# Between the two stages: two tiles loaded early with their last two heads picked by TensorE, a second buffer of transposed rows, and the last results copied in halves

## The edit

Heads 62 and 63 (`LATE = 2`) of the first two tiles no longer come from `x1` in DRAM. Ahead of time, at head 30, their places in `x1` are filled with the unprocessed rows of `x`; the two tiles are loaded once heads 0 to 61 are stored, and transposed as they are, tile 0 before the masked copy of head 63. After the masked copies TensorE multiplies the rows of heads 62 and 63 in SBUF by a 128 x 4 selection of the batches, and VectorE copies the result over those two heads' columns of `plain`. `plain` has two buffers. In the last tiles (`rest_of_tiles`) the result is copied as two halves of 512 columns, the first after `half_done`, and the table's values for the store are read before the copy.

The diff, cut to its core:

```diff
+LATE = 2
-        plain = place("plain", [L], F32)
+        plain = [place(f"plain{i}", [L], F32) for i in range(BUFS)]
+        early = place("early", [2 * BUFS], F32)
+        late_ps = turned_ps[:, 0, 0:CH * 2 * BUFS * LATE].rearrange("p (c s h) -> p c s h", c=CH, h=LATE)
@@ scalar
+            def fill_x1(h):
+                act.dma_start(x1_rows(h), x[:, h, :].rearrange("b (q l) -> b q l", q=4)).then_inc(x1_filled, 16)
...
-                    if h >= 1:
+                    if 1 <= h < H - LATE + 1:
                         store_x1(h - 1)
+                    if h == FILL_AT:
+                        for late in range(H - LATE, H):
+                            fill_x1(late)
...
-                store_x1(H - 1)
...
+                def copy_halves(pair, t, s):
+                    act.wait_ge(out_stored[s], (pair + 1) * 32)
+                    act.wait_ge(half_done, t + 1 + FREE)
+                    nc.scalar.copy(res[s][:, 0:HALF], prod_ps[:, s, 0:HALF]).then_inc(half_copied, 1)
+                    act.wait_ge(tile_done, t + 1 + FREE)
+                    nc.scalar.copy(res[s][:, HALF:L], prod_ps[:, s, HALF:L]).then_inc(out_copied, 1)
...
+                for s in range(XBUFS):
+                    act.wait_ge(x_stored[s], 16 * len(range(s, H - LATE, XBUFS)))
+                act.wait_ge(x1_filled, 16 * LATE)
+                for t in range(BUFS):
+                    load_batches(first[t], t)
+                for t in range(BUFS):
+                    act.wait_ge(tile_loaded[t], 32)
+                for h in range(H - LATE, H):
+                    store_x1(h)
+                for t in range(BUFS):
+                    tile_parts(t, t)
                 for s in range(XBUFS):
                     act.wait_ge(x_stored[s], 16 * len(range(s, H, XBUFS)))
                 for t in range(BUFS):
-                    load_batches(first[t], t)
-                for t in range(BUFS):
-                    tile_parts(t, t)
                     load_tile(t + BUFS, t)
...
                 def rest_of_tiles(t):
-                        copy_result(t // BUFS, t, s)
+                        places = places_of(t)
+                        copy_halves(t // BUFS, t, s)
+                        act.wait_ge(half_copied, t - (SURE - CHUNK) + 1)
...
-                        store_result(t, s)
+                        store_result(t, s, places)
@@ vector
             def copy_rows():
+                link(V.tensor_copy(early[:, :], picked[:, 0:2 * BUFS]))
...
+            def turn_early(t):
+                dve.wait_ge(tile_loaded[t], 32)
+                link(V.transpose(plain[t][:, :].rearrange("p (c o r) -> p o c r", c=CH, r=32),
+                                 xn[t][:, :].rearrange("p (o r c) -> p o c r", c=CH, r=32)))
+            def add_late(t):
+                V.tensor_copy(plain[t][:, :].rearrange("p (c e h) -> p c e h", c=CH, h=H)[:, :, :, H - LATE:H],
+                              late_ps[:, :, 2 * t:2 * t + 2, :]).then_inc(tile_turned, 1)
...
+                turn_early(0)
                 filtered(H - 1, width)
...
             dve.wait_ge(x1_done, H)
+            dve.wait_ge(late_turned, 1)
+            add_late(0)
+            turn_early(1)
+            add_late(1)
...
             def tile_turn(pair, t, s):
-                if not isinstance(t, int) or t:
-                    dve.wait_ge(tile_low, t)
-                V.transpose(plain[:, :]...
+                if not isinstance(t, int):
+                    dve.wait_ge(tile_low, t - 1)
+                V.transpose(plain[s][:, :]...
...
-            tile_turn(0, 0, 0)
-            tile_turn(0, 1, 1)
@@ tensor
+                for i, h in enumerate(range(H - LATE, H)):
+                    pe.wait_ge(x1_done, h + 1)
+                    for c in range(CH):
+                        ins = T.matmul(late_ps[:, c, :, i], x_in[h % XBUFS][:, c::CH], early[:, :], start=True, stop=True,
+                                       skip_group_check=True)
+                ins.then_inc(late_turned, 1)
```

More of the change, by code:

```diff
@@ L197, in cond_resid_kernel @@
         t_low = sem("t_low")
+        late_turned = sem("late_turned")
+        x1_filled = sem("x1_filled")
         conv_done = sem("conv_done")
@@ L211, in cond_resid_kernel @@
         tile_done = sem("tile_done")
+        half_copied = sem("half_copied")
         out_copied = sem("out_copied")
@@ L226, in cond_resid_kernel @@
         SPLIT = 6
+        FILL_AT = 30
         def g_buf(g):
@@ L379, in tile_rest @@
                 high, low = (u_split[s][:, i, :, :].rearrange("p c b -> p (c b)") for i in range(2))
-                nc.gpsimd.tensor_tensor(low, plain[:, :], high, ALU.subtract).then_inc(tile_low, 1)
+                nc.gpsimd.tensor_tensor(low, plain[s][:, :], high, ALU.subtract).then_inc(tile_low, 1)
             with pool.Fori(0, SURE // BUFS) as pair:
@@ L444, in rows_high, with x1_rows @@
                                turned_ps[:, h % BUFS, :]).then_inc(u_high, 1)
+            def x1_rows(h):
+                c, t = h % 32, h // 32
+                return x1.rearrange("b q (c t) l -> b q c t l", t=2)[:, :, c, t, :]
+            def fill_x1(h):
+                act.dma_start(x1_rows(h), x[:, h, :].rearrange("b (q l) -> b q l", q=4)).then_inc(x1_filled, 16)
             def store_x1(h):
                 act.wait_ge(x1_done, h + 1)
-                c, t = h % 32, h // 32
-                dst = x1.rearrange("b q (c t) l -> b q c t l", t=2)[:, :, c, t, :]
-                act.dma_start(dst, x_in[h % XBUFS][:, :].rearrange("b (q l) -> b q l", q=4)
+                act.dma_start(x1_rows(h), x_in[h % XBUFS][:, :].rearrange("b (q l) -> b q l", q=4)
                               ).then_inc(x_stored[h % XBUFS], 16)
@@ L506, in tile_parts @@
                     act.wait_ge(tile_done, t - BUFS + 1 + FREE)
-                    nc.scalar.copy(u_split[s][:, 0, :, :].rearrange("p c b -> p (c b)"), plain[:, :]
+                    nc.scalar.copy(u_split[s][:, 0, :, :].rearrange("p c b -> p (c b)"), plain[s][:, :]
                                    ).then_inc(tile_high, 1)
@@ L514, in copy_result, with places_of, store_result @@
                     nc.scalar.copy(res[s][:, :], prod_ps[:, s, :]).then_inc(out_copied, 1)
-                def store_result(t, s):
+                def copy_halves(pair, t, s):
[4 more added lines that the diff above has]
+                    nc.scalar.copy(res[s][:, HALF:L], prod_ps[:, s, HALF:L]).then_inc(out_copied, 1)
+                def places_of(t):
+                    return [(act.value_load(table[0:1, bass.ds(t * 2 + e, 1)], min_val=0, max_val=B - 1),
+                             act.value_load(table[0:1, bass.ds(t * 2 + (e + LIVE_AT), 1)], min_val=0, max_val=1))
+                            for e in range(2)]
+                def store_result(t, s, places):
                     act.wait_ge(out_copied, t + 1 + FREE)
-                    for e in range(2):
-                        b = act.value_load(table[0:1, bass.ds(t * 2 + e, 1)], min_val=0, max_val=B - 1)
-                        live = act.value_load(table[0:1, bass.ds(t * 2 + (e + LIVE_AT), 1)], min_val=0, max_val=1)
+                    for e, (b, live) in enumerate(places):
                         act.dma_start(out[bass.ds(b, 1), :, :].rearrange("o h l -> (o h) l"),
@@ L526, in _ @@
                 for s in range(XBUFS):
-                    act.wait_ge(x_stored[s], 16 * len(range(s, H, XBUFS)))
+                    act.wait_ge(x_stored[s], 16 * len(range(s, H - LATE, XBUFS)))
+                act.wait_ge(x1_filled, 16 * LATE)
                 for t in range(BUFS):
@@ L530, in _ @@
                 for t in range(BUFS):
+                    act.wait_ge(tile_loaded[t], 32)
+                for h in range(H - LATE, H):
+                    store_x1(h)
+                for t in range(BUFS):
                     tile_parts(t, t)
+                for s in range(XBUFS):
+                    act.wait_ge(x_stored[s], 16 * len(range(s, H, XBUFS)))
+                for t in range(BUFS):
                     load_tile(t + BUFS, t)
@@ L539, in _ @@
                         tile_parts(t + 2, s)
-                        store_result(t, s)
+                        store_result(t, s, places_of(t))
                         load_tile(t + 4, s)
@@ L905, in factors, with tile_turn @@
                     second_factor(3)
+            def tile_turn(pair, t, s):
+                dve.wait_ge(tile_loaded[s], (pair + 1) * 32)
+                if not isinstance(t, int):
+                    dve.wait_ge(tile_low, t - 1)
+                V.transpose(plain[s][:, :].rearrange("p (c o r) -> p o c r", c=CH, r=32),
+                            xn[s][:, :].rearrange("p (o r c) -> p o c r", c=CH, r=32)).then_inc(tile_turned, 1)
+            def turn_early(t):
[5 more added lines that the diff above has]
+                              late_ps[:, :, 2 * t:2 * t + 2, :]).then_inc(tile_turned, 1)
             def filter_stage(width):
@@ L949, in _ @@
             dve.wait_ge(x1_done, H)
```

(10 more changed lines are left out.)

## What the kernel has to compute

```python
def reference(x, itok_B_78_3631, itok_B_0_15, L0..., L1_cond_weight):
    # stage 1: per head a long convolution with a filter K[h, :], a skip D[h], cut at each batch's length
    K = 2.0 * einsum('hn,hnl->hl', Ct, exp(P)).real
    y = irfft(rfft(x, n=2*L) * rfft(K, n=2*L)[None])[..., :L] + x * D[:, None]
    x = x + y * (arange(L)[None, :] < length[:, None])[:, None, :]
    # stage 2: per batch one of 16 matrices of 1024 x 1024
    return x + einsum('bsi,boi->bso', x, weight[adapter_ids])
```

## Where the time went without the edit

| what | value |
|---|---|
| time, median of 3 runs | 1253.47 us (1252.49 to 1255.73) |
| profiled execution: its own time, its span | 1255.51 us, 1253.0 us |
| busy: PE, VectorE, ScalarE, GpSimd | 1188.6 (95%), 966.2 (77%), 295.4 (24%), 182.2 us (15%) |
| L1164 products of stage 2 | 3312 matmuls, 756.4 us, 391 ns each |
| L1089 products of stage 1 | 2304 matmuls, 376.2 us |
| L1051 transposes of stage 1 | 512 matmuls, 71.7 us |
| L838 masked copy on VectorE | 64, 1203 ns each |
| L959 transpose of a tile | 69, 2133 ns each |
| L865 and L869, split of a matrix piece | 64 each, 1404 and 2527 ns each |
| L514 copy of a result | 69, 1016 ns each |

### Its profile

The page is one execution under the profiler, slowest core; times in us unless marked ns, Lnnn a source line. Parts: engine busy times, 40 slices in busy tenths (PEclk is TensorE's granted clock), DMA queues, the critical chain, the costliest instruction groups (busy, mean ns, idle before and its releaser), DMA issues.

```text
span 1253.0 us, 22188 instructions
## 1 busy us (share of the span) xinstructions
PE 1188.6 (95%) x6284; PEld 1045.9 (83%) x6285; DVE 966.2 (77%) x715; ACT 295.4 (24%) x302; POOL 182.2 (15%) x101
## 2 busy tenths in 40 slices
PE   1799999999999987999999999999999998999996
PEld 1799999999999985888888888888887887888885
DVE  7687848778876558999959898855969949959950
ACT  2343432323333311111111111111111120121120
POOL 2000000000000002222122222222221220222220
PEclk9999999999999997999999999999999999999998
DMA  6477777989999846688857798583766767685832
GB/s 171 154 213 242 235 228 243 284 276 279 273 275 271 281 148 155 159 197 204 184 136 183 177 214 185 145 200 99 182 162 159 169 167 159 161 198 131 196 76 45
DMA packets 154840, 238.60 MB, mean 190 GB/s; under 512 B 14114, under 2 KB 112546, under 8 KB 154786
## 3 DMA queue, kind: packets, MB, share of 16 engines
q1 hardware_dynamic: 90882, 134.61, 41.9%
q10 hardware_dynamic: 63904, 103.31, 29.5%
HBM read 170.46 MB, written 70.03 MB: 192 GB/s over the span
## 4 chain that ended last, share of the span: by engine, by line
issue 75%; PE 15%; POOL 6%; DVE 2%; DVEq 0%; POOLq 0%; DMA 0%; SPq 0%; ACT 0%
PE prod_ps L1164 15%; POOL u_split L380 5%; DVE wt L865 0%; DVE wt L869 0%; DVE turned L860 0%; DMA c_sb<-in_L_cond_C_dram 0%; POOLq L382 0%; POOL big L368 0%; DVE exps L596 0%; DVE small L596 0%; DVE exps L588 0%; DVEq L995 0%; ACT res L514 0%; DVE raw L858 0%; POOL big L367 0%
## 5 line engine op out<-in xcount | busy, mean ns | idle before, releaser
L1164 PE MATMUL prod_ps<-wt,u_split 128*128 x3312 | 756.4, 391 | 19.0 <-ACT u_split L507 14.6
L1164 PEld LDWEIGHTS prod_ps<-wt,u_split 128*128 128x128 f32 x3312 | 624.5, 189 | 150.5 <-issue 20.7
L1089 PE MATMUL prod_ps<-t_split,u_split 128*128 128x400 f32 (+7 forms) x2304 | 376.2, 320 | 2.6 <-ACT t_split L437 1.4
L1089 PEld LDWEIGHTS prod_ps<-t_split,u_split 128*128 128x128 f32 x2304 | 362.8, 190 | 12.4 <-DVE u_split L759 1.7
L380 POOL TENSOR_TENSOR u_split<-plain,u_split 128x1024 fp32r<-128x1024 f32 x69 | 173.2, 2510 | 1021.6 <-ACT u_split L507 1021.6
L860 DVE STREAM_TRANSPOSE turned<-raw 128x2048 f32<-128x2048 f32 x64 | 265.8, 4153 | 2.2
L959 DVE STREAM_TRANSPOSE plain<-xn 128x1024 f32<-128x1024 f32 x69 | 147.1, 2133 | 112.3 <-POOL u_split L380 111.8
L514 ACT COPY res<-prod_ps 128x1024 f32<-128x1024 f32 x69 | 70.1, 1016 | 538.3 <-PE prod_ps L1164 395.8
L869 DVE TENSOR_TENSOR wt<-turned,wt 128x2048 f32 (+1 forms) x64 | 161.8, 2527 | 8.7 <-DVE wt L865 2.4
L838 DVE COPY_PREDICATED x_in<-live,prod_ps 128x912 f32<-128x912 uint8 x64 | 77.0, 1203 | 53.1 <-PE prod_ps L1089 53.0
L759 DVE TENSOR_TENSOR u_split<-turned_ps,u_split 128x1024 fp32r<-128x1024 f32 x64 | 78.2, 1221 | 47.5 <-ACT u_split L443 47.5
(11 more groups left out here) (159 smaller groups left out, 114.7 us busy)
## 6 DMA issues: line engine op xcount, KB each, us to landing
raw<-in_L_cond_weight_dram SPq DMA_DIRECT2D x256, 256.0 KB, 5.4
xn<-x_dram ACTq DMA_DIRECT2D x138, 256.0 KB, 3.8
out_dram<-res ACTq DMA_DIRECT2D x138, 256.0 KB
x_in<-in_x_dram SPq DMA_DIRECT2D x64, 512.0 KB, 4.9
strip<-kpad_dram SPq DMA_DIRECT2D x64, 512.0 KB, 6.1
x_dram<-x_in ACTq DMA_DIRECT2D x64, 512.0 KB, 6.3
kpad_dram<-kmat SPq DMA_DIRECT2D x3, 64.0 KB, 3.5
kpad_dram<-kmat SPq DMA_DIRECT2D x2, 32.0 KB, 1.7
```

The source lines that it names most:

```text
L1089: ins = T.matmul(acc[:, lo:hi], u[:, lhs, m, :], t[:, rhs, lo - P * m:hi - P * m], start=(m == 0 and (lhs, rhs) == (0, 0)), stop=(P * m + ...
L1164: ins = T.matmul(prod_ps[:, s, HALF * half:HALF * half + HALF], u_split[s][:, lhs, c, :], wt[:, bass.ds(at_buf + at_w, HALF)], start=(c == ...
```

## Expected

The prediction took TensorE to bound both stages. Its terms, 7.5 + 2 + 2.5 - 1.5 = 10.5 us gained, led to 1243 us, between 1238.5 and 1249.

## On the chip

Run time stayed within half a per cent, down by 0.19%.

The kernel after takes 1250.83 us (median of 20 runs, 1248.20 to 1254.72) against 1253.32 us (20 runs, 1252.22 to 1255.73) in the kernel before. The ratio is 0.9981 with a 95% interval of 0.9974 to 0.9989: 2.4 us faster (1.4 to 3.3), which is less than 0.3%. 10.5 us were forecast. The profiled execution of the kernel after took 1253.92 us with a span of 1252.1 us, so it is one of the longer ones.

A forecast was written before the change was run, and what follows sets the result against it.

The forecast's parts named there:

- the price of the picks: Between the stages, after the masked copy of head 63: picking the heads and copying them over costs an estimated 1.6 us.
- Store, load and transpose come off the path between the stages: Between the stages: without these three in the chain, the first product comes at about 471.1 instead of 478.67, 7.5 us gained.
- Two of the 3.1 us that the first tile loses by the clock would come back: Tile 0 of stage 2: a gap of 5 us with some matmuls in it gives back about 2 of 3.1 us.
- 2.5 us at the end: From the last copy to the last stores: half a copy and no table reads between save about 2.5 us.
- VectorE would make TensorE wait 1.5 us in the first tiles: First tiles of stage 2: VectorE hardly earlier, TensorE 9 us earlier, so TensorE may wait; 1.5 us taken off the gain.
- TensorE stands still only between the stages and after the last product: Whole kernel: TensorE is idle only for 12.44 us between the stages and after the last product.

## Looking back

### Why the forecast was wrong

The step that failed is the price of the picks, the matmuls with which TensorE takes the rows of heads 62 and 63 out for the first two tiles. The forecast estimated 1.6 us for picking two heads' rows with TensorE and copying them over, a term for which it had no row. From the end of the masked copy of head 63 to the end of the copy of the picked columns it was 6.2 us (469.90 to 476.13): the sixteen picks took 7.74 us, only 1.8 us of them ran before that masked copy ended, and the copy of the picked columns waited for the last one. So between the last product of stage 1 and the first of stage 2, 3.0 us were gained instead of 7.5. With only two of the sixteen picks done, the same stretch took 1.0 us, and the kernel 1245.2 us against 1250.8 us; by the ratios to the kernel before this is 5.4 us (3.3 to 7.5) out of the 8.1 us that were missing (10.5 forecast, 2.4 measured). This is the main cause.

What made the picks dear can be read from their records. A record takes 242 ns on the mean with every eighth column as the stationary operand, but 120 ns with neighbouring columns: with that alone changed, the picks took 3.83 us, the time between the last product of stage 1 and the first of stage 2 was 5.6 us instead of 9.5, and the kernel took 1243.4 us. And each of the 16 picks leaves two records, where a transpose of the same 128 x 128 shape leaves one (512 records for 64 heads of 8); this was read and not varied. The four moving columns, by which one is tempted to price a pick, were the same at 242 and at 120 ns.

The other terms, point by point:

- Store, load and transpose come off the path between the stages: right. The loads left 4.2 us after the store of head 61 and the transpose followed 3.4 us later, 4.1 and 3.5 were forecast, and it held the masked copy of head 63 up by 0.5 us, as forecast. With two picks, 4.1 us went from the last product of stage 1 to the first of stage 2, where the forecast had 4.9 and the kernel before has 12.4.
- Two of the 3.1 us that the first tile loses by the clock would come back: not shown. The first tile took 12.7 us instead of 14.0 in the two traces, but it also took 12.7 in the kernel before with only the last results copied in halves, 13.2 in the kernel before with only the fill of `x1` added, and 13.7 and 12.8 in those with 5.6 and 4.1 us between the stages. TensorE was at its lower clock at the start of the tile, or fell to it there, in all of them.
- 2.5 us at the end: 1.6 in the trace. The forecast counted the 2.84 us over which the two last stores are issued, but the last tile holds one batch and its second store moves nothing; the end stands 9 us behind the first store in both kernels. The halves and the early reading of the table, put alone into the kernel before, gave a ratio of 0.9998 (0.9989 to 1.0007), so the runs show between 1.4 us of gain and 0.9 of loss.
- VectorE would make TensorE wait 1.5 us in the first tiles: it did not. Even with the first product 4.1 us behind stage 1, VectorE had tile 2's rows ready just as tile 1 ended.
- TensorE stands still only between the stages and after the last product: it does not. In the trace of the kernel before it is idle for 32.8 of the first 120 us, which the change does not touch, and for 6.5 us in all at two places in stage 2, around 950 and 1050 us, which the forecast left out.

What stays open: with only two picks done, the time between the stages gives 8.3 us, the end 1.6 in its trace and the first tile between nothing and 1.2, together 9.9 to 11.1 us, but the runs gave 7.8 (5.9 to 9.7), so up to 5 us went elsewhere. Candidates are the fill of `x1` at head 30, whose ratio alone was 1.0008 (0.9998 to 1.0017), and the two places around 950 and 1050 us, where TensorE waits for VectorE and a matrix's load in all the kernels, for 2 to 4 us, and sometimes loses another 1.4 to 2.8 us behind such a wait at a lower clock: twice in the trace with two picks, never in the one with neighbouring columns. One trace of each kernel cannot say whether the change shifts how often that happens. The granted clock of each run, as a mean over the execution, says a little more: it was 0.994 or 0.995 in all four runs with neighbouring columns, 0.985 to 0.994 in the 20 of the kernel after (median 0.990), and 0.988 to 0.995 in the four with two picks. So all the runs with neighbouring columns, and not the traced one alone, were at or above the highest of the kernel after. How much of that lies between the stages and how much at the two places was not traced run by run, and nothing was tried that takes these waits away.

### What to carry to other kernels

Price a matmul with a tiny moving operand by the load of its stationary operand: count the records that one instruction leaves, and look at the step with which the stationary columns lie in memory, before taking the time of a contiguous transpose of the same shape. When work is moved off a critical chain, price what replaces it on the same chain as carefully as what leaves. Before counting a store at the end, look whether its data moves at all. Before giving a change the credit for a microsecond in one trace, look whether the same stretch moves as much between kernels that are alike there.

### What the hardware showed

- A stationary operand of 128 columns of fp32 at steps of 32 bytes took 335 ns to load by the records, against 192 ns for neighbouring columns, and the mean time of a record went from 120 to 242 ns. The strided loads kept the same time (313 to 336 ns), and their products started 234 to 239 ns apart, when the granted clock fell from 1.00 to 0.50 under them, and with two picks at 1.00 they took 312 to 334 ns. So it was not TensorE's granted clock that bound them.
- The clock fell in the middle of the strided picks, with TensorE busy by its records without a gap: 1.00 from 468.2 to 470.4 us and 0.50 from 470.4 to 475.8. With neighbouring columns it held 1.00 through all 3.8 us of picks. 0.50 of the full 2.4 GHz is the lower of the two levels, 1.2 GHz.
- In stage 2 waits of 2.47 to 3.78 us were followed by a stretch at a lower mean clock or by slower products, which cost 1.4 to 2.8 us more, while others of 1.76 to 2.61 us left the clock at 1.00: kernels that are the same at that place came out either way.
- A store whose condition was false was issued but moved no packets: of two stores of 256 KB the queue carried 80 packets and 0.26 MB.
